# Zero products on TensorE ahead of the input, and a new order of ScalarE's work in the first convolution

## What was changed

The diff touches three engines. VectorE first writes zeros into 512 columns of `scaled`, and TensorE multiplies them three times (`HOLD`) into PSUM bank 0 before it waits for constants and for x. ScalarE takes the square root right after its fifth copy, followed by the scaling of chunk 0; chunks 1 and 2 are scaled after the seventh and the eighth copy, the others after that.

```diff
@@ -71,6 +71,7 @@
 WB = 6
 AB_BANK = (5, 0, 1, 2, 4, 5, 6, 7)
 CF = 128
+HOLD = 3
 XB_SP = 11
 ENT = -(-PLANE // 128) * 128
 NT = ENT // 128
@@ -253,6 +254,7 @@
         const_loaded, weight_loaded, spec_loaded = sem("const_loaded"), sem("weight_loaded"), sem("spec_loaded")
         pad_zeroed, conv_added = sem("pad_zeroed"), sem("conv_added")
         first_consts_loaded, front_loaded = sem("first_consts_loaded"), sem("front_loaded")
+        zeros_made = sem("zeros_made")
         bands_made, raw_bias_ready = sem("bands_made"), sem("raw_bias_ready")
         xt_done, xt_copied, raw_done, raw_scaled = sem("xt_done"), sem("xt_copied"), sem("raw_done"), sem("raw_scaled")
         ab_zeroed, xb_zeroed, taps_made = sem("ab_zeroed"), sem("xb_zeroed"), sem("taps_made")
@@ -527,19 +529,26 @@
             def into_u(c):
                 return regU[:, c * CW:(c + 1) * CW].rearrange("p (h w) -> p h w", w=W)
 
+            def scale_raw(c):
+                eng.wait_ge(raw_done, c + 1)
+                eng.activation(scaled[:, c * CW:(c + 1) * CW], PS[:, c % 4, :], ACT.Identity,
+                               bias=raw_bias[:, 0:1], scale=rstd[:, 0:1]).then_inc(raw_scaled, 1)
+
             for g in range(CH):
                 if g == 4:
                     eng.dma_start(spc[:, :], spec_d).then_inc(spec_loaded, 16)
                     eng.dma_start(cst[:, CF:CONST_W], const_d[:, CF:CONST_W]).then_inc(const_loaded, 16)
                 eng.wait_ge(xt_done, g + 1)
                 copy(regH[:, g * 512:(g + 1) * 512], PS[:, 6 + g % 2, :]).then_inc(xt_copied, 1)
-            eng.wait_ge(var_ready, 1)
-            eng.activation(std[:, :], var_eps[:, :], ACT.Sqrt).then_inc(std_ready, 1)
-            eng.wait_ge(raw_bias_ready, 1)
-            for c in range(CH):
-                eng.wait_ge(raw_done, c + 1)
-                eng.activation(scaled[:, c * CW:(c + 1) * CW], PS[:, c % 4, :], ACT.Identity,
-                               bias=raw_bias[:, 0:1], scale=rstd[:, 0:1]).then_inc(raw_scaled, 1)
+                if g == 4:
+                    eng.wait_ge(var_ready, 1)
+                    eng.activation(std[:, :], var_eps[:, :], ACT.Sqrt).then_inc(std_ready, 1)
+                    eng.wait_ge(raw_bias_ready, 1)
+                    scale_raw(0)
+                if g > 5:
+                    scale_raw(g - 5)
+            for c in range(3, CH):
+                scale_raw(c)
 
             def ab_copy(q, bank, half):
                 eng.wait_ge(ab_done, q + 1)
@@ -793,6 +802,7 @@
                 link(ins)
 
 
+            eng.memset(scaled[:, 0:512], 0.0).then_inc(zeros_made, 1)
             eng.wait_ge(first_consts_loaded, 16)
             eng.wait_ge(front_loaded, 16)
             bv = bands.rearrange("p (n w) -> p n w", w=W)
@@ -1110,6 +1120,9 @@
                     ins = mm(out[:, 3, 1], Xt[:, T - 1, :], bands[:, 320:384], False, True)
                 ins.then_inc(raw_done, 1)
 
+            eng.wait_ge(zeros_made, 1)
+            for _ in range(HOLD):
+                mm(PS[:, 0, :], scaled[:, 0:128], scaled[:, 0:512])
             eng.wait_ge(first_consts_loaded, 16)
             turn_x(0)
             turn_x(1)
```

## The program it belongs to

```python
x = x + _L0_conv_ref(_gn(x), L0_conv_kernel)      # one 3x3 kernel for all planes, edge padding
x = x + _L1_conv_ref(_gn(x), L1_conv_kernel)      # depthwise 3x3
x = x + _L2_conv_ref(_gn(x), ...)                 # spectral: rfft2, products of 16x16 modes, irfft2
x = x + _L3_conv_ref(_gn(x), ...)                 # deformable 3x3, layer norm, sigmoid gate

def _gn(v, G=32, eps=1e-05):                      # 32 groups of 32 channels: each plane by itself
    ...
    m, s = mean and variance of each plane
    return (g - m) / jnp.sqrt(s + eps)
```

## Where the time went without the edit

| | |
|---|---|
| median of 3 runs | 929.23 us |
| profiled execution's own time | 932.12 us |
| its span, mean granted clock | 929.8 us, 0.933 |
| PE busy | 774.8 us (83%) |
| DVE busy | 698.1 us (75%) |
| ACT busy | 579.6 us (62%) |
| chain that ended last | PE 65%, DVE 14%, ACT 6%, DMA 6% |
| input x: first quarter's chain ends | 5.69 us |
| load of spc (1056.0 KB), issue to landing | 4.9 us |
| load of the rest of cst (1034.5 KB), issue to landing | 8.4 us |

### One profiled run, no edit

The page is one execution under the profiler, slowest core; times in us unless marked ns, Lnnn a source line. Parts: engine busy times, 40 slices in busy tenths (PEclk is TensorE's granted clock), DMA queues, the critical chain, the costliest instruction groups (busy, mean ns, idle before and its releaser), DMA issues.

```text
span 929.8 us, 24694 instructions
## 1 busy us (share of the span) xinstructions
PE 774.8 (83%) x9654; PEld 486.1 (52%) x9654; DVE 698.1 (75%) x972; ACT 579.6 (62%) x766; POOL 416.1 (45%) x439
## 2 busy tenths in 40 slices
PE   6798788037969942899999999999999999999996
PEld 6645477014449931455555555555555555555553
DVE  3687424008937691988998998998998998999986
ACT  1513524002143342988888888888888888888884
POOL 6000010000010027577676677677676676677640
PEclk9899979657979975999999999999999999999999
DMA  5100410350005488568868868768768778777750
GB/s 174 62 0 1 90 36 3 46 90 0 1 10 161 115 240 232 155 188 232 236 183 239 228 186 250 213 192 246 210 199 248 201 201 249 202 202 249 198 163 13
DMA packets 97170, 142.82 MB, mean 154 GB/s; under 512 B 42704, under 2 KB 81200, under 8 KB 92544
## 3 DMA queue, kind: packets, MB, share of 16 engines
q1 hardware_dynamic: 84240, 114.53, 43.3%
q0 software_dynamic: 12448, 25.35, 10.3%
q10 hardware_dynamic: 432, 2.21, 0.6%
HBM read 109.01 MB, written 14.68 MB: 133 GB/s over the span
## 4 chain that ended last, share of the span: by engine, by line
PE 65%; DVE 14%; ACT 6%; DMA 6%; SPq 4%; issue 4%; DVEq 0%; ACTq 0%
PE PS L1078 61%; DVE regH L968 4%; ACT regL L672 3%; DVE regL L1016 3%; DVE X L786 2%; PE PS L1357 2%; DVE regW L1016 2%; PE PS L1256 1%; SPq L363 1%; DMA mix_swap<-regU 1%; ACT PAD L521 1%; DMA regW<-y_swap 1%; DMA u_swap<-regU 1%; PE PS L1087 1%; DMA regH<-u_swap 1%
## 5 line engine op out<-in xcount | busy, mean ns | idle before, releaser
L471 POOL DMA_INDIRECT regW<-patch_table,regW x384 | 384.4, 1001 | 132.6 <-issue 107.3
L1078 PE MATMUL PS<-regL 64*128 64x384 f32 x1152 | 227.3, 509 | 18.2 <-DMA regW<-taps 17.6
L1016 DVE SCALAR_TENSOR_TENSOR regW<-regW,PS 128x768 f32<-128x768 f32 x192 | 180.3, 953 | 33.5 <-PE PS L1078 33.3
L1016 DVE SCALAR_TENSOR_TENSOR regL<-regL,PS 128x768 f32<-128x768 f32 x192 | 178.6, 953 | 34.9 <-PE PS L1078 34.6
L672 ACT ACTIVATE regL<-regW,spc 128x768 f32<-128x768 f32 x192 | 174.1, 926 | 47.2 <-PE PS L1078 31.4
L672 ACT ACTIVATE regW<-regW,spc 128x768 f32<-128x768 f32 x192 | 169.9, 926 | 26.7 <-PE PS L1078 23.1
L1078 PEld LDWEIGHTS PS<-regL 64*128 64x128 f32 x1152 | 101.2, 188 | 90.7 <-issue 20.6
L1078 PE MATMUL PS<-regL,regW 64*128 64x384 f32 x384 | 87.9, 535 | 34.9 <-DVE regL L1016 21.1
L1078 PE MATMUL PS<-regL,spc 128*32 128x128 f32 x2560 | 110.4, 277 | 0.2 <-DVE regL L1016 0.2
L1078 PEld LDWEIGHTS PS<-regL,spc 128*32 128x32 f32 x2560 | 80.4, 109 | 52.2 <-issue 50.6
L968 DVE TENSOR_REDUCE regH<-regW 128x192 f32<-128x768 f32 x64 | 96.6, 1510 | 0.0
(11 more groups left out here) (122 smaller groups left out, 794.0 us busy)
## 6 DMA issues: line engine op xcount, KB each, us to landing
regW<-positions SPq DMA_DIRECT2D x32, 1536.0 KB
regL<-positions SPq DMA_DIRECT2D x64, 288.0 KB
patch_table<-regL SPq DMA_DIRECT2D x35, 256.0 KB, 3.2
regW<-patch_table,regW POOLq DMA_INDIRECT x384
regL<-positions SPq DMA_DIRECT2D x64, 96.0 KB
regW<-taps SPq DMA_DIRECT2D x64, 88.0 KB
regL<-taps SPq DMA_DIRECT2D x32, 160.0 KB
regL<-taps SPq DMA_DIRECT2D x32, 144.0 KB
```

Of the source, the lines that this page charges most:

```text
L471: eng.indirect_dma_start(G[:, u, q * 128:(q + 1) * 128], None, table_d, bass.IndirectOffsetOnAxis(ap=slot[:, u, q:q + 1], axis=0)).then_in ...
L1016: eng.scalar_tensor_tensor(out=e, in0=e, scalar=1.0, in1=PS[:, 2 * v:2 * v + 2, 0:GN], op0=ALU.min, op1=ALU.mult).then_inc(z_ready, 1)
L1078: return eng.matmul(out, lhsT, rhs, start=start, stop=stop)
```

## Forecast, written ahead of the run

VectorE was taken as bound by two late loads, whose issue TensorE's pace sets. Savings of 4.3 us (convolutions) and 1.2 us (transposes), less 0.7 us late start, were summed as 4.9 us, for 924.2 us, range 921.8 to 927.0.

## On the chip

Change in run time: -0.54%.

The changed kernel takes 924.28 us (median of 17 runs, 920.51 to 927.43) against 928.21 us for the kernel before in as many runs (925.55 to 932.67). The ratio is 0.9946, interval 0.9930 to 0.9961: 5.0 us less, interval 3.6 to 6.5 us (the ratio times 928.21); the two medians lie 3.9 us apart. The ratios here are taken of fast runs, which leaves out one run of 2559.75 us among the ten of the kernel with the loads issued late.

What follows compares the result with a forecast made beforehand.

Steps and rivals of the forecast that it cites:

- VectorE is bound by the late loads, not by TensorE: First 40 us: VectorE starts its sums when two loads land at 28.80 us, then works unbroken to 38.90 us.
- Filling TensorE's gap of 2.26 us is worth little: TensorE's idle time before the last 80 products: its result would be wanted only 0.1 us sooner.
- The early stretch runs at 1.2 GHz although the profile prints a granted clock of 1.00: Before 20.8 us: TensorE runs slow, a raw convolution taking 4.50 us early and 2.34 us later.
- Three zero products reach from 1.4 to 6.5 us and delay the turning by 0.7 us: Kernel start: six records at 0.85 us, 5.1 us in all, keep TensorE busy into the turning of x.
- The faster pace was expected from 5 to 8 us on: Early TensorE work: the unbroken zeros and turning bring 2.4 GHz from 5 to 8 us on.
- The sum of 4.9 us at the fourth copy: Ahead of the fourth copy: convolutions save 4.3 us, transposes 1.2 us, less 0.7 us late start; loads issue at 15 us.
- The second convolution starts at 1.2 GHz as before, give or take 0.8 us: Start of the second convolution: the same slow clock as before the change, within 0.8 us.
- The way to slower: Kernel start: broken work does not hold or raise the clock, zeros delay the first turning 0.7 us; 930.0 us, chance 0.03.

## Looking back

### Why the prediction was right

The forecast was 924.2 us, with faster as the likely outcome, and 924.28 us was measured, 5.0 us less by the ratio. That the levels agree to 0.1 us is luck: the forecast started from 929.23 us, the median of three runs, and the median of 17 is 928.21 us, only 3.9 us above the changed kernel's. **The main cause is that zeros multiplied up to the arrival of x bring TensorE to its faster pace before the first convolution, which takes 2.42 instead of 4.50 us, and this brings forward both things that VectorE needs: the scaled chunks, and the loads of `spc` and `cst`, which ScalarE issues behind the fourth turned copy, at 15.5 instead of 20.0 us. In the changed kernel, with ScalarE's new order, the loads are the later of the two, and VectorE starts and ends 4.65 and 4.77 us sooner.** With one zero product instead of three and the same new order, the first convolution took 4.50 us again and the kernel 0.9988 of the time before (0.9966 to 1.0010), against 0.9946 (0.9930 to 0.9961) with three. With the three kept and only the loads issued at 19.1 us, VectorE's last addition fell back from 34.1 to 36.5 us, half of its lead, and the kernel took 0.9985 of the time before (0.9964 to 1.0005), in which no gain can be measured.

- *VectorE is bound by the late loads, not by TensorE.* Right for the changed kernel, but only half of it for the one before. In the changed kernel VectorE waited 6.4 us for `cst` while scaled chunks lay ready, and with zeros and late loads 9.7 us. In the kernel before the two limits ended together: ScalarE's scaling of the last chunk ended at 38.88 us and VectorE's last addition began at 38.90 us, and the chain that ended last runs through that scaling and TensorE's 80 products, not through the load. In a second execution VectorE waited 0.38 us for that chunk. By these rows an earlier load alone would have moved the last addition hardly at all (an estimate from these rows; no run tried it). The forecast held because the faster pace shortens both paths: with the zeros and ScalarE's old order the last addition came at 33.19 us, 5.7 us sooner, and it waited for the scaling. With no zeros, the new order and the loads issued at 14.2 us, it began at 35.6 us, and the kernel took 923.55 us against 928.08 us: the order and the earlier issue together gain, and how much is due to each was not measured.
- *Filling TensorE's gap of 2.26 us is worth little.* Right in the traces: with the zeros in and ScalarE's old order, the gap was there in full (2.27 us), and VectorE's last addition waited 0.16 us because of it; in a second execution of the kernel before it waited 0.38 us. The forecast said 0.1 us. The timed ratio with the new order alone, 0.9978 (0.9959 to 0.9998), can hold more than that. Its one profile shows a rise of TensorE's pace by 14.5 us that the order cannot have caused, since TensorE's work up to there is the same, so whether the order has a worth of its own beyond 0.4 us stays open.
- *The early stretch runs at 1.2 GHz although the profile prints a granted clock of 1.00.* The paces say so: 20 products took 4.50 us at 8.5 us and 2.34 us at 23.9 us in the kernel before, and 2.42 us at 9.0 us after the change. The first zero products were 0.85 us apart, as are products of the same size in the second convolution, where the printed clock is 0.50. The Trainium skill's page "TensorE: Matmul & The Clock Gate", section "What's actually happening", states that the default state is the throttled one and that activity releases it. The traces agree: the same convolution took 4.50 us without the zeros and 2.42 us behind them.
- *Three zero products reach from 1.4 to 6.5 us and delay the turning by 0.7 us.* Nearly: they lasted from 1.48 to 6.97 us, and the turning began 0.92 us later than before. The faster pace was expected from 5 to 8 us on. It came with the fifth zero record, near 4.8 us, with the zeros alone, and during the turning, after 6.8 us, in the changed kernel.
- *The sum of 4.9 us at the fourth copy.* It was 4.50 us. (The forecast's own terms, 4.3 and 1.2 less 0.7, add up to 4.8, and 4.9 below 929.23 is 924.3; both slips are small.) The first convolution began 0.49 us later (9.03 against 8.54 us); from there to the start of the second took 3.54 instead of 6.04 us, 2.50 us less; from that to the fourth copy 2.93 instead of 5.42 us, 2.49 us less. The two convolutions gave 4.2 of this, close to the forecast 4.3, and the rest, mostly the turning, 0.8 instead of 1.2 us; the late start cost 0.5 instead of 0.7 us.
- *What was mis-sized is how firm that sum is.* It was taken from one profile in which TensorE stayed slow to 20.8 us. Without the full three zero products the second convolution took 4.53 us in two executions, 4.00, 3.98 and 2.44 us in three others, and the loads were issued at 17.4 us where it took 2.44 us. So the zeros are worth 4.8 us against a late rise of the pace and about 2 us (35.99 against 34.13 us at the last addition) against an early one. The Trainium skill's page "TensorE: Matmul & The Clock Gate", section "What's actually happening", says that the number of slow matmuls at the start differs from run to run, and names a spread of about half a microsecond for the point of change. Here, where the work has gaps, the spread of the pace's rise is some 6 us (14.5 to about 21 us), and the measurement decides.
- *The second convolution starts at 1.2 GHz as before, give or take 0.8 us.* Right. TensorE idled 6.13 us ahead of it instead of 3.85 us, the granted clock was 0.50 at its start in both, and VectorE's first sum came 6.23 us after that start (38.51 to 44.74 us) instead of 7.04 us (43.30 to 50.34 us). The 0.8 us come from where the clock rose: 0.50 was granted for about 4.8 us after that start before, and for about 3.2 us in the changed kernel. What sets that is open; the distance was 6.30 us with zeros and late loads, 7.31 us with early loads and no zeros, and 6.84 us with the zeros and the old order.
- *The way to slower* had the zeros fail to raise the clock and only delay the turning, for 930.0 us. It did not come about, as the zeros did raise it. The nearest run is the kernel with one zero product: 1.92 us of idling before x, the first convolution at 4.50 us again, and a time of 0.9988 (0.9966 to 1.0010). Even that was not slower.

### What to carry to other kernels

When an engine's pace changes, look for what it issues or releases along the way: here two loads stood behind the fourth copy, and they were what VectorE waited for in the changed kernel. A wait seen just ahead of a stretch is not yet its limit: before the change VectorE waited 0.82 us for the load, and yet the last scaled chunk came within 0.02 us of its last use, so that only what moved both could gain. Three zero products that ran on into the turning of x brought the faster pace; one product with 1.9 us of idling behind it brought no gain that could be measured, and whether its length or the gap was to blame was not tried apart. Read a start-up stretch by the durations of equal operations and from more than one profile, since a printed clock of 1.00 and a single trace both misled about it.

### What the runs showed of the hardware that was not expected

- The granted clock prints 1.00 up to the first change that the profile records, even where equal work takes 4.50 us at 8.5 us and 2.34 us at 23.9 us. With 0.50 printed, the weight loads of the second convolution are 0.85 us apart, and with 1.00 they are 0.43 us apart.
- In the kernels without a full stretch of zeros, the rise of the pace fell anywhere from about 14.5 us, where the second convolution took 2.44 us, to about 21 us, where in the second execution of the kernel before the third one still took 2.64 us.
- The load of `cst`, the same bytes behind the same load of `spc`, took 8.2 to 8.4 us from issue to landing in the six profiles in which the two loads stand ahead of the fifth copy, whatever the time of issue (14.7 to 20.5 us), and 7.0 us in both others (ahead of the fourth copy, issued at 14.5 us, and ahead of the eighth, at 19.5 us). In the kernel before the last part is a trickle: 240 GB/s at 26 to 27 us, then 8 GB/s to the landing at 28.8 us. With the loads ahead of the eighth copy 348 GB/s moved in the last stretch, 25 to 26 us. Why is open.
- The Trainium skill's page "TensorE: Matmul & The Clock Gate", section "What's actually happening", puts the cost of the clock's ramp at under 1% of a typical kernel. The traces agree: the 4.8 us gained at the end of the first convolution are 0.5% of 928 us.
